# Starting the attention of batch 0 before batch 1 has its queries and keys

**Profile.** The page is one execution under the profiler, slowest core; times in us unless marked ns, Lnnn a source line. Parts: engine busy times, 40 slices in busy tenths (PEclk is TensorE's granted clock), DMA queues, the critical chain, the costliest instruction groups (busy, mean ns, idle before and its releaser), DMA issues.

```text
span 314.8 us, 5298 instructions
## 1 busy us (share of the span) xinstructions
PE 276.5 (88%) x1738; PEld 184.1 (58%) x1738; DVE 240.9 (77%) x689; ACT 198.2 (63%) x396; POOL 157.6 (50%) x231
## 2 busy tenths in 40 slices
PE   4988595989989999987999795987899989999984
PEld 1465372655545554554547453544859989888863
DVE  3788977899999886687696999913556464999993
ACT  0812466898989998874993676677473743543460
POOL 4766203666666666463652654487664049640000
PEclk9955978699999999999899799799999999999998
DMA  5996359799978899996254356303940018211001
GB/s 187 339 387 250 129 182 302 231 360 321 324 284 292 290 307 240 274 335 241 96 200 135 133 176 227 133 35 116 348 167 18 18 48 289 57 36 36 0 0 33
DMA packets 36695, 59.63 MB, mean 189 GB/s; under 512 B 2219, under 2 KB 14484, under 8 KB 36668
## 3 DMA queue, kind: packets, MB, share of 16 engines
q1 hardware_dynamic: 34812, 54.47, 52.2%
q0 software_dynamic: 1520, 4.73, 4.2%
q10 hardware_dynamic: 336, 0.09, 0.1%
HBM read 52.06 MB, written 7.23 MB: 188 GB/s over the span
## 4 chain that ended last, share of the span: by engine, by line
PE 42%; DVE 38%; ACT 6%; issue 6%; DMA 4%; POOL 2%; SPq 1%; ACTq 0%; DVEq 0%; POOLq 0%
PE bank L948 14%; DVE ring L1358 7%; PE bank L959 7%; DVE hid L1588 6%; DVE hid L1596 5%; PE bank L938 4%; PE bank L1095 3%; DVE bank L1349 3%; PE bank L1001 2%; PE bank L977 2%; DVE zn L1260 2%; PE bank L1008 2%; PE bank L1108 2%; DVE stats L1245 2%; POOL probs L521 2%
## 5 line engine op out<-in xcount | busy, mean ns | idle before, releaser
L535 POOL TENSOR_SCALAR ring<-ring,row_max 128x512 f32<-128x512 f32 x128 | 88.2, 700 | 72.3 <-DVE row_max L1358 72.3
L1358 DVE CUSTOM_DVE_ANT_0 ring<-bank,ring 128x512 f32<-128x512 f32 x128 | 82.8, 685 | 13.4 <-PE bank L938 12.9
L948 PE MATMUL bank<-early,ring 128*128 128x128 f32 x512 | 75.8, 291 | 9.5 <-ACT probs L689 8.9
L689 ACT ACTIVATE probs<-bank 128x512 f32<-128x512 f32 x128 | 71.5, 595 | 13.9 <-PE bank L948 13.6
L948 PEld LDWEIGHTS bank<-early,ring 128*128 128x128 f32 x512 | 57.6, 147 | 29.7 <-POOL ring L535 16.3
L677 ACT ACTIVATE bank<-mask 128x512 f32<-128x512 uint8 x85 | 51.2, 604 | 20.8 <-DVE row_max L1358 19.4
L959 PE MATMUL bank<-probs,v_st 128*32 128x512 f32 x256 | 33.9, 617 | 0.8 <-ACT ctx_t L698 0.8
L797 ACT ACTIVATE hid<-hid 128x512 fp32r<-128x512 f32 x32 | 20.1, 632 | 20.1 <-DVE hid L1588 19.5
L1349 DVE TENSOR_SCALAR bank<-mask 128x512 f32<-128x512 uint8 x43 | 29.6, 689 | 2.0 <-PE bank L928 2.0
L938 PE MATMUL bank<-qk_st 64*128 64x512 bf16 x128 | 26.4, 405 | 3.3 <-DVE bank L1349 2.0
L568 POOL TENSOR_TENSOR w_rest<-w_own,w_hi 128x512 fp32r<-128x512 f32 x16 | 20.3, 1307 | 12.6 <-PE bank L1044 7.9
(11 more groups left out here) (244 smaller groups left out, 447.1 us busy)
## 6 DMA issues: line engine op xcount, KB each, us to landing
ring<-in_bias SPq DMA_DIRECT2D x32, 1024.0 KB, 6.9
w_own<-in_experts SPq DMA_DIRECT2D x8, 512.0 KB, 3.7
qk_st<-q_parts SPq DMA_DIRECT2D x16, 128.0 KB
qk_st<-k_parts SPq DMA_DIRECT2D x16, 128.0 KB
qk_st<-gate_rows SPq DMA_DIRECT2D x8, 256.0 KB, 5.1
q_parts<-probs SPq DMA_DIRECT2D x4, 384.0 KB, 3.3
k_parts<-probs SPq DMA_DIRECT2D x4, 384.0 KB, 4.0
late<-in_late SPq DMA_DIRECT2D x1, 1020.0 KB, 7.5
```

Source lines behind the costliest of these rows:

```text
L535: pool.tensor_scalar(ring[:, slot, j, :], ring[:, slot, j, :], -1.0, row_max[:, n:n + 1], ALU.mult, ALU.add).then_inc(shift_done, 1)
L689: act.activation(probs[:, group % 2, j, :, qt * P:(qt + 1) * P], turned_ps[j % 2][:, :].rearrange("p (k q) -> p k q", k=QT), ACT.Exp, scal ...
L948: last = pe.transpose(turned_ps[j % 2][:, k * P:(k + 1) * P], ring[:, unit % RING, j, k * P:(k + 1) * P], ident)
L1358: dve.tensor_tensor_reduce(ring[:, slot, j, :], score_ps[j][:, :], ring[:, slot, j, :], 1.0, -3.0e38, ALU.add, ALU.max, row_max[:, n:n + 1 ...
```

**Starting point.**

| | before |
|---|---|
| median of 3 runs | 319.01 us (317.02 to 320.72) |
| profiled execution, its own time | 316.62 us |
| its span in the profile | 314.8 us |
| PE busy | 276.5 us (88%) |
| DVE busy | 240.9 us (77%) |
| ACT busy | 198.2 us (63%) |
| POOL busy | 157.6 us (50%) |
| mean granted TensorE clock | 0.937 |

**Computes.**

```python
# x: [2, 512, 128]; 16 heads of 8; bias: [2, 16, 512, 512]; mask: [2, 1, 512, 512]
x = adapter(x, expert chosen per batch)            # small matmuls, residual, layer norm, gamma/beta
x = rotate(x, theta, phi)                          # pairs of channels
x = ln(x) * (1 + scale) + shift                    # scale, shift from silu(sin_emb(t)) @ W_ada
q, k, v = (heads(x @ W + b) for W, b in ((Wq, bq), (Wk, bk), (Wv, bv)))
scores = q / sqrt(8) @ k.T + bias
probs = softmax(where(mask, -inf, scores))
x = x + (probs @ v) @ Wo + bo
x = x + gelu2(ln(x) * g2 + beta2 @ W1 + b1) @ W2 + b2
x = x + moe(style(ln(x)))                          # 8 experts, top 2; the style comes from a small net
```

**Modification.** Batch 0's part of the prelude is put first: the expert selection is split by batch, `root(0, 1)` and `affine(0)` come early on ACT, batch 0's q and k are projected and split before batch 1 is normalised and rotated on DVE, and the small style net (`hyp`) runs on PE and ACT after the splits. Batch 1's transposes, projections and splits become steps of units 1 to 6; its rests are taken on POOL, and its scratch lies in `ff_a` and `ctx_t`. The swap of the rotation moves from POOL to DVE. The mask minima leave the units: those of batch 0 come before unit 0, those of batch 1 after unit 31 on DVE. Only four bias tiles are asked for ahead of the parts; the DRAM array of the parts is laid out so that one DMA loads the q or the k of a stack (two before). More matmuls without use (`keep_busy`) stand in PE's stream.

```diff
         def load_stack(group):
-                for stack, dram in ((q_st, q_dram), (k_st, k_dram)):
-                    source = dram[b].rearrange("r (g h c t) s -> g h r c (t s)", g=NH // HG, h=2, c=DH)
-                    for h in range(2):
-                        sp.dma_start(stack[64 * h:64 * h + 64, g, :, :].rearrange("p t s -> p (t s)"),
-                                     source[g, h]).then_inc(stack_in[g], 16)
+                heads = slice(2 * DH * g, 2 * DH * (g + 1))
+                for kind in range(2):
+                    source = qk_dram[b, kind, :, heads].rearrange("t x r s -> (x r) t s")
+                    sp.dma_start(qk_st[:, kind, g, :, :], source).then_inc(stack_in[g], 16)
...
-            for u in range(RING):
+            for u in range(QT):
                 load_bias(u)
+            write_parts(0, range(PARTS))
+            sp.wait_ge(stacks_out[0], 16 * 2 * PARTS)
+            load_stack(0)
+            for u in range(QT, RING):
+                load_bias(u)
+            load_stack(1)
             sp.dma_start(eb2[:, :], eb2_d).then_inc(in_eb2, 16)
             sp.dma_start(place[:, :], place_d).then_inc(in_place, 16)
-            write_parts(0)
-            sp.wait_ge(stacks_out[0], 16 * 2 * PARTS)
-            load_stack(0)
-            load_stack(1)
-            write_parts(1)
             load_stack(2)
             load_stack(3)
...
         # GpSimd, in unit s after shift(s, j)
+                    if s == 4 and j % 2:
+                        split(1, j // 2, 0, part_hi, rest_ready)
+                    if s == 6 and j % 2:
+                        split(1, j // 2, 1, part_mid, part_lo)
...
         # ScalarE
+            root(0, 0)
+            root(0, 1)
+            affine(0)
+            root(1, 0)
+            split(0, 0, qk_float, part_hi)
+            split(0, 1, rest_ready, part_mid)
             (the six activations of the style net)
+            root(1, 1)
...
+                if s == 1:
+                    affine(1)
+                if s == 3:
+                    split(1, 0, qk_float, part_hi)
+                if s == 5:
+                    split(1, 1, rest_ready, part_mid)
...
         # TensorE, ahead of the units
+            residual(0)
+            expert(0)
+            keep_busy(4, bank[7])
+            adapter_up(0)
+            residual(1)
+            keep_busy(12, bank[7])
+            expert(1)
+            keep_busy(5, bank[7])
+            adapter_up(1)
             (ada)
+            keep_busy(32, bank[7])
+            pe.wait_ge(var_ready[0], 2)
+            keep_busy(12, bank[7])
+            turn_rows_of(0)
+            keep_busy(5, bank[7])
+            queries_and_keys(0)
+            value_rows(0)
             (the style net, with keep_busy(4, bank[4]) after each of four steps)
+            keep_busy(12, bank[4])
+            pe.wait_ge(stacks_out[0], 16 * 2 * PARTS)
+            keep_busy(16, bank[4])
...
         # TensorE, in the units
+                    if s == 1 and j == 0:
+                        turn_rows_of(1)
+                    if s == 2 and j == 2:
+                        queries_and_keys(1)
+                    if s == 3 and j == 2:
+                        value_rows(1)
...
         # VectorE, ahead of the units
             rotate: both halves of the swap, on DVE
+            normalise(0, 1)
             adapter_out(1)
-            normalise(0, 1)
...
+            subject()
+            for kind in range(2):
+                q_and_k(0, kind)
+            for level, (arrived, done) in enumerate(((part_hi, rest_ready), (part_mid, part_lo))):
+                for kind in range(2):
+                    split(0, kind, level, arrived, done)
             normalise(1, 0)
             rotate(1)
-            q_and_k(0)
+            values_of(0)
             normalise(1, 1)
-            split(0, 0, part_hi, rest_ready)
-            split(0, 1, part_mid, part_lo)
-            values_of(0)
+            masked_rows(0)
...
-            q_and_k(1)
-            split(1, 0, part_hi, rest_ready)
-            split(1, 1, part_mid, part_lo)
-            values_of(1)
+            def second_batch(s, j):
+                if s == 3 and j % 2:
+                    q_and_k(1, j // 2)
+                if (s, j) == (4, 1):
+                    values_of(1)
...
-                if s < NT:
-                    link(dve.tensor_reduce(all_masked[:, 0, s:s + 1], mask[:, s, :].bitcast(U16), AX_X, ALU.min))
```

More of the change, by code:

```diff
@@ L208, in build @@
         flat = probs[:, :, :, :, :].rearrange("p a h k s -> p (a h k s)")
-        qk_f = [flat[:, 8192 * b:8192 * b + 2048].rearrange("p (n c) -> p n c", n=4) for b in range(B)]
-        parts = [flat[:, 8192 * b + 2048:8192 * b + 3584].bitcast(BF16)
-                 .rearrange("p (i n s) -> p i n s", i=2, n=PARTS) for b in range(B)]
+        qk_f = [flat[:, 0:2048].rearrange("p (n c) -> p n c", n=4), ff_a]
+        parts = [home[:, 0:1536].bitcast(BF16).rearrange("p (i n s) -> p i n s", i=2, n=PARTS)
+                 for home in (flat[:, 2048:3584], ctx_t[:, 1:NH // HG, :].rearrange("p n s -> p (n s)"))]
         sel_prod = flat[0:A, 4096:4096 + B * A * E0].rearrange("p (b o e) -> p b o e", b=B, o=A)
@@ L369, in load_bias, with write_parts @@
                              ).then_inc(bias_in[slot], 16)
-            def write_parts(b):
-                for level, arrived in enumerate((part_hi, part_mid, part_lo)):
-                    for kind, dram in enumerate((q_dram, k_dram)):
+            def write_parts(b, levels):
+                for level in levels:
+                    arrived = (part_hi, part_mid, part_lo)[level]
+                    for kind in range(2):
                         sp.wait_ge(arrived, 2 * b + kind + 1)
@@ L412, in _ @@
                 group = (u + RING) // QT
-                if (u + RING) % QT == 0 and NH // HG <= group < NG:
+                first = group == NH // HG
+                if first and (u + RING) % QT < PARTS:
+                    write_parts(1, ((u + RING) % QT,))
+                if (u + RING) % QT == (PARTS if first else 0) and NH // HG <= group < NG:
+                    if first:
+                        sp.wait_ge(stacks_out[1], 16 * 2 * PARTS)
                     sp.wait_ge(qk_done, HG * QT * (group - NH // HG + 1))
@@ L466, in _ @@
             pool.wait_ge(ones_ready, 1)
+            pool.memset(v_all[:, :, :, :, :], 1.0).then_inc(v_pad, 1)
+            pool.memset(v_st[:, :, :, :, :], 0.0).then_inc(v_pad, 1)
             pool.wait_ge(ids_ready, 1)
@@ L512, in rotation @@
                 pool.tensor_copy(small[:, 55:56], minus_half[:, 0:1]).then_inc(rot_ready, 1)
[L514 to L522, removed]
             rotation(0)
-            swap(0)
             rotation(1)
-            swap(1)
-            pool.memset(v_st[:, :, :, :, :], 0.0).then_inc(v_pad, 1)
-            pool.memset(v_all[:, :, :, :, :], 1.0).then_inc(v_pad, 1)
             def shift(unit, j):
@@ L569, in rests, with split @@
                                        ALU.subtract).then_inc(w_ready, 1)
+            def split(b, kind, level, arrived, done):
+                pool.wait_ge(arrived, 2 * b + kind + 1)
+                dest = parts[b][:, kind, 2, :] if level else qk_f[b][:, 2 * kind + 1, :]
+                pool.tensor_tensor(dest, qk_f[b][:, 2 * kind + level, :], parts[b][:, kind, level, :],
+                                   ALU.subtract).then_inc(done, 1)
             for s in range(UNITS):
@@ L609, in _ @@
             act.dma_start(pack32[:, :], pack32_d).then_inc(in_p32, 16)
+            act.wait_ge(ones_set, 1)
+            act.activation(small[:, 56:57], ones[:, 0:1], ACT.Gelu)
             act.wait_ge(in_p32, 16)
@@ L623, in root, with affine, split @@
                 act.activation(rstd[:, half(b)], rstd[:, half(b)], ACT.Sqrt).then_inc(rstd_ready[b], 1)
-            root(0, 0)
+            def affine(b):
+                act.wait_ge(turned[b], 1)
+                act.wait_ge(ada_ready, 1)
+                act.activation(xt[:, tokens(b)], bank[(0, 6)[b]][:, :], ACT.Identity, bias=ada[:, 2 + b:3 + b],
+                               scale=ada[:, b:b + 1]).then_inc(affine_done[b], 1)
+            def split(b, level, arrived, done):
+                for kind in range(2):
+                    act.wait_ge(arrived, 2 * b + kind + 1)
+                    act.activation(parts[b][:, kind, level, :], qk_f[b][:, 2 * kind + level, :], ACT.Copy
+                                   ).then_inc(done, 1)
+            act.activation(silu_e, trig[:, 0:2], ACT.Exp, scale=-1.0).then_inc(silu_exp_done, 1)
+            root(0, 0)
+            root(0, 1)
[3 more added lines that the diff above has]
+            split(0, 1, rest_ready, part_mid)
             act.wait_ge(in_late, 32)
-            ps = bank[6]
+            ps = bank[1]
             act.wait_ge(hyp_mm, 1)
@@ L639, in _ @@
             act.activation(bet, ps[:, 10:12], ACT.Identity, bias=L["sty_b2"][:, 1:2]).then_inc(hyp_in, 1)
[L641 to L657, removed]
```

(118 more changed lines are left out.)

49 lines of the change are left out of this document (24 added, 25 removed).

**Effect.** Run time went down by 1.2%.

| | before | after |
|---|---|---|
| median | 318.01 us of 4 runs (316.4 to 320.72) | 314.13 us of 4 runs (311.47 to 314.58) |
| ratio after to before | | 0.9879, 95% interval 0.9833 to 0.9924 |
| profiled span | 314.8 us | 312.3 us |
| mean granted TensorE clock | 0.937 | 0.949 |

A forecast was written before the change was run, and what follows sets the result against it. The prediction took a serial prelude to bound the kernel, with the first bias addition at 49.92 us. From 319.0, minus 5.1 for the earlier start, plus 1.6 taken back in units 1 to 6, gave 315.5 us, range 311.0 to 319.0.

The forecast's parts named there:

- The start: First bias addition, at unit 0: forecast near 44.8 us instead of 49.92, minus 5.1 us.
- what ends last: Ahead of unit 0: DVE (VectorE) forecast to finish last, the stack being there near 40 us.
- free at 43.5: Prelude: DVE (VectorE) forecast to finish its work ahead of the first addition at 43.5 us.
- The third parts of queries and keys: Batch 0's prelude: third parts forecast done near 32 us instead of 39.
- the queue's terms behind them: DVE after batch 0's parts: batch 1's normalisation and rotation 5.8, values 0.9, second normalisation 1.4, minima 2.2, small ones 0.4 us.
- The pay-back in the units: Units 1 to 6: forecast to take back 1.6 us of the earlier start.
- 3.2 us more: ScalarE (ACT) in units 1 to 6: gets an affine and four copies, 0.64 us each, 3.2 us.
- 1.1 less: VectorE (DVE) in units 1 to 6: forecast to get 2.3 us and lose 3.4 us of minima.
- TensorE's 4 us: Units 1 to 6: TensorE gets about 4 us, mostly before the context products begin.
- The mask minima that leave the units: Units: minima forecast as 3.4 us that DVE loses there.
- The rests on POOL: Units 1 to 6: rests at 1307 ns forecast to fit POOL's idle time.
- The way to be slower: Full units: projections and rests delay other work, TensorE's clock stays low longer, costing 8 us: 322 us; slower 0.06.

**Why the prediction was right in its number, and where its steps missed.**

The kernel was forecast at 315.5 us from 319.0 and came to 314.13, from 318.01 in the runs beside it. The main cause of the gain: **unit 0 of the attention starts 5.36 us earlier (first bias addition at 44.56 instead of 49.92 us) and only 2.87 us of that are paid back by unit 9, which starts 2.49 us earlier; and it is the matmuls without use that the change adds to TensorE's prelude (fillers, below) on which this gain hangs.** With these as few as before up to the transposes of batch 0, unit 0 started at 47.53, unit 9 at 87.20 against 87.05 before, and the kernel took 0.9977 of the time before instead of 0.9879: the rest of the change then brings unit 0 2.39 us earlier and pays 2.54 back.

- *The start, forecast at 44.8 us.* It was 44.56, and what ends last is what was forecast: VectorE's queue and not the stacks (the query and key parts read back from DRAM); VectorE was forecast to be free at 43.5 and was at 43.27. That the number fits so well is in part luck. The third parts of queries and keys were forecast near 32 us and were done at 33.06; the queue's terms behind them add up to 10.7, which gives 42.7 and not 43.5, and they took 10.21. And 2.97 us of the early start hang on the fillers, which the forecast did not count; without them the start was 47.53.
- *What lies behind VectorE's queue was missed.* The second addition runs 1.46 us after the first, at 46.02, since ScalarE loads the table of the style net's logarithm (1.28 us, from 43.34) ahead of its mask seeds, the writes of the mask into the score banks. The Trainium skill, page "ScalarE: Activation LUTs", section "What ACT_TABLE_LOAD costs", gives about 1283 ns for the load, which this trace shows too.
- *The fillers were not priced.* The forecast counted orders of work, loads and operations; that TensorE projects batch 0's queries and keys in 2.00 us instead of 3.78 was in no term of it. The 3.78 stands in the trace before, at a granted clock of 0.50.
- *The pay-back in the units was forecast at 1.6 us and was 2.87* (40.00 us for units 0 to 8 instead of 37.13). This is the mis-sized term. ScalarE was given 3.2 us more, VectorE 1.1 less, and TensorE's 4 us were taken to fit mostly ahead of the context products. With all of batch 1's work in the units cut, the units 0 to 9 took 3.44 us less; with TensorE's projections alone cut 1.71 less, with ScalarE's affine and copies alone cut 1.60 less, of which 1.35 and 1.23 lie behind the first two units (one trace each, and neither kernel stands clear of the changed one by its timed ratio). TensorE had idle time there, but its 1.88 us of queries and keys stand in one piece between a unit's transposes and its next scores, and VectorE waited 2.07 us behind them.
- *The mask minima that leave the units were taken as 3.4 us that VectorE loses.* In the kernel before, where VectorE was busy 35.23 of 37.13 us in units 0 to 8, moving them alone gave a ratio of 0.9922. In the changed kernel they gave nothing: put back into the units, they let unit 0 start 2.05 us earlier and cost 1.65 by unit 9 (ratio 0.9847, with an interval that holds 0.9879).
- *What the change is named for is neutral.* With batch 1's projections put back ahead of unit 0 and all else of the change kept, unit 0 started 4.75 us later, unit 9 only 0.34 us later, and the ratio was 0.9873. So unit 0's early start is not needed for the gain: there it is 0.61 us of start and 1.54 us less in the nine units.
- *The rests on POOL* (what is left of a query or key when a rounded part is taken off) were forecast to fit at 1307 ns each; in the units they took 1.16 and 1.17 us and stood between shifts. Their own cost was not tried.
- *The way to be slower, a low TensorE clock in the first units, did not come*: the granted clock over units 0 to 8 was 0.91 before and after. In the first two it was lower than before, 0.59 against 0.71, but they took 8.39 us against 8.47.
- *Not tried alone* were the swap on VectorE, the single load for the queries or keys of a stack, and ScalarE's early load of its first table.

The parts do not add up. On the kernel before, the moved minima gave 0.9922, and fillers added also between the steps of the style net 1.0104; in the new order the fillers carry the gain and the minima nothing. The number was near since the start came out right, with uncounted help of the fillers, since the missing 1.3 us of pay-back is small beside it, and since the medians differ by 3.9 us where the traces differ by 2.5; not since each step held.

**What to carry to other kernels.**

Work moved from a serial prelude into a steady state buys time only if some engine has a gap there of the shape of the piece: here 4.75 us of earlier start cost 4.4 us in full units, though no engine was busy more than 89% in them. Price each part on the path that it lands on, for the same eight small reductions were worth about 2 us in one order of work and nothing in the other. Matmuls without use can pay where little on the path waits behind them; where a short chain of small steps waits for each group, as for the style net in the kernel before, they cost more than they brought (1.0% of the time).

**What the runs showed of the hardware.**

- *A busy TensorE is not always at its full clock.* In the kernel before with more fillers TensorE was busy 9.65 of the 10 us from 20 to 30, all of it at a granted 0.50; in the changed kernel 9.68 of 10 gave 0.79, and in the changed kernel with few fillers, at 6.00 of 10, it was 0.50. The Trainium skill, page "TensorE: Matmul & The Clock Gate", Part 1, ties the half and the full rate to how busy the engine has been; by that alone the first two should not differ, and the measurement decides. What makes them differ was not tried.
- *The prelude's clock differs between kernels whose work in TensorE's prelude is the same.* With TensorE's projections in the units cut, the 4 us from 12 us on ran at 0.50, in the changed kernel at 1.00, and unit 0 started at 46.34 instead of 44.56. The two stretches, of that kernel and then of the changed one:

```profile
12.00:16.00 4.00, 4.00 (x19) 3.34 (x19) 2.91 (x16) 2.22 (x4) 3.86 (x13) 0.50 1.05 384
```

```profile
12.00:16.00 4.00, 4.00 (x28) 2.59 (x27) 3.24 (x17) 2.15 (x4) 3.85 (x13) 1.00 1.04 385
```

The same page of the Trainium skill says that the number of matmuls that run at the half rate at a kernel's start varies from run to run; these traces agree with that. The clock of these 4 us alone does not set the start: with ScalarE's work in the units cut they ran at 0.58, and unit 0 started at 44.64. A start read from one trace is good to no better than the 1.8 us between two of them.
- *The clock differs late in the units too.* The work of units 20 to 23 is the same in the changed kernel and its variants. With ScalarE's work in units 1 to 5 cut they took 26.47 us, with batch 1's projections put back ahead of unit 0 24.21 (the granted clock is the third figure from the end of each row):

```profile
128.41:154.88 26.47, 23.00 (x130) 12.64 (x131) 18.78 (x57) 17.38 (x34) 12.84 (x17) 0.87 0.53 191
```

```profile
130.29:154.50 24.21, 20.12 (x130) 11.37 (x131) 18.79 (x57) 17.18 (x34) 12.85 (x17) 1.00 0.60 212
```

In the first trace unit 9 starts 1.52 us ahead of the changed kernel's and unit 31, at 199.69, 0.11 behind it. A lead read at unit 9 need not reach the end, which is why the ratios decide here and not the traces.
